# Moving the first batches' norms, turnings and the output projection forward, between attention and experts, and dropping a cast from the maxima

## The edit

1. The parts of the maxima: the first bf16 part is no longer made by a cast on VectorE. It is the upper half of each f32 word, read through a view, and only the subtraction for the second part stays.
2. The norms of batches 0 to 2 move into the last two attention units. VectorE takes an inverse square root in integer and multiply steps (three Newton steps) instead of ScalarE's square root, and scales batches 0 to 2 alone; batches 0 and 1 are turned by TensorE and copied out by VectorE inside the last unit.
3. TensorE projects the first tile right behind the last values, then the others; batch 2 is turned behind tile 3, batch 3 behind the layer definitions, just ahead of tiles 12 to 15. GpSimd keeps one half of the scaling of batch 3.
4. Three of eight W3 and b3 are loaded inside the last four units; four W1 come first behind the loop, then the slots, and five W3 follow the second gather of rows. The rows of `sums` are stored by ScalarE's queue.
5. The W2 of odd tiles is copied into `vbuf`, no longer into `x_all`.

```diff
-        mx = sb("mx", [P, 2, 2, 2, KB], F32)
-        mparts = sb("mparts", [P, 2, 2, 2, 2, KB], BF16)
+        mx = sb("mx", [P, 2, 2, 2, 2 * KB], F32)
+        mparts = mx[:, :, :, :, :].rearrange("p r s q n -> p (r s q n)").bitcast(BF16).rearrange(
+            "p (r s q n w) -> p r s q n w", r=2, s=2, q=2, w=2)[:, :, :, :, :, 1]
...
             def max_parts(i, r):
-                dve.tensor_copy(mp[:, :, 0], m).then_inc(mx_step, 1)
-                dve.wait_ge(mx_step, 4 * i + r + 1)
-                dve.tensor_tensor(mp[:, :, 1], m, mp[:, :, 0], ALU.subtract).then_inc(mp_ready, 1)
+                dve.tensor_tensor(mp[:, :, 1], mx[:, r % 2, :, 0, :], mp[:, :, 0], ALU.subtract
+                                  ).then_inc(mp_ready, 1)
...
# SyncE, in the last four units
+                if tail and r > 0:
+                    load_w3(NE - 4 + r)
+                if tail and r == 3:
+                    sp.wait_ge(v_ready, 9)
+                    sp.dma_start(b3_all, b3...).then_inc(b3_in, 16)
# SyncE, behind the loop
-            for e in range(NE):
-                sp.dma_start(w3v[:, e, :, :], W3[e]...).then_inc(w3_in, 16)
-                if e >= NE - late_experts:
-                    sp.dma_start(w1v[:, e], W1[e]...).then_inc(w3_in, 16)
-            sp.dma_start(b3_all, b3...).then_inc(b3_in, 16)
-            for b in range(B):
-                sp.wait_ge(proj_read, KB * (b + 1))
-                sp.dma_start(sums[b * T:(b + 1) * T]..., x_all[:, b * KB:(b + 1) * KB, :]).then_inc(sums_in, 16)
+            for e in range(NE - late_experts, NE):
+                sp.dma_start(w1v[:, e], W1[e]...).then_inc(w1_late, 16)
+            for k in range(4):
+                sp.wait_ge(scattered[k], 16 * (UNITS // 4))
+            sp.dma_start(slot_sb[:, :, :], slot_rows...).then_inc(slots_in, 16)
+            sp.wait_ge(gathered[1], 16)
+            for e in range(FREE_EXPERT):          # 5
+                load_w3(e)
...
# GpSimd
             pool.wait_ge(idx_ready, 1)
-            for j in range(4):
-                gather(j)
+            gather(0)
+            gather(1)
+            pool.wait_ge(norms_ready, 1)
+            scale_pair(pool, B - 1, 1, 1.0).then_inc(scaled_last[1], 1)
+            gather(2)
+            gather(3)
...
# VectorE, inside the last two units
+            def early_norms():
+                n = B - 1
+                x, y, h = rms[:, 0:n, :], rinv[:, 0:n, :], ssq_b[:, 0:n]
+                dve.wait_ge(ssq_done, HG * n + 1)
+                e.then_wait(dve.tensor_scalar(x, h, 1.0 / VD, EPS, ALU.mult, ALU.add))
+                ... (two integer steps, one scaling)
+                for _ in range(3):
+                    e.then_wait(dve.tensor_tensor(h, y, y, ALU.mult))
+                    e.then_wait(dve.tensor_tensor(h, h, x, ALU.mult))
+                    e.then_wait(dve.scalar_tensor_tensor(out=y, in0=h, scalar=1.5, in1=y, op0=ALU.add, op1=ALU.mult))
+                for b in range(2):
+                    for k in range(KC):
+                        scale_pair(dve, b, k, c).then_inc(scaled, 1)
+            def turn_early():
+                for k in range(KC):
+                    scale_pair(dve, 2, k, c).then_inc(scaled, 1)
+                dve.wait_ge(v_ready, 13)
+                for b in range(2):
+                    dve.wait_ge(dT_ps, b + 1)
+                    for k in range(KC):
+                        dve.tensor_copy(dT[b][:, k, :], bank[2 * b + k][:, :]).then_inc(dT_early, 1)
...
                         normalize(i, r)
+                    if tail and r == 2 and g == N_AT:
+                        early_norms()
+                    if tail and r == 3 and g == N_AT:
+                        turn_early()
...
# VectorE, behind the loop: batch 3's norms stand between the sums of tiles 3 to 6; then
+            copy_w(0, 0, e[0]); copy_w(0, 1, e[1])
+            dve.wait_ge(sums_lo, 16 * 3)
+            copy_w(1, 0, e[0])
+            add_projected(12)
+            add_projected(13)
+            copy_w(1, 1, e[1])
+            add_projected(14)
+            add_projected(15)
...
# TensorE, in the last unit, in two of the places where scores stood
+                    if what == "A" and tail and r == 3:
+                        batch = next(turns)              # None, 0, None, 1, None, None
+                        if batch is not None:
+                            turn_differences(batch)
# TensorE, behind the loop
+            pe.transpose(bank[4][:, 0:2 * NE * HC], b12[:, :], ...).then_inc(b12T_ps, 1)
+            project(0)
             turn_rows(UNITS // 4, 0)
+            for tt in range(1, 4):
+                project(tt)
+            turn_differences(2)
+            for tt in range(4, 12):
+                project(tt)
...
+            turn_differences(3)
+            for tt in range(12, TT):
+                project(tt)
             turn_x(0, 0)
             turn_x(0, 1)
             layer1(0, 0)
             layer1(0, 1)
+            pe.wait_ge(proj_read, TT)
+            pe.wait_ge(w3_in, 16 * NE)
```

More of the change, by code:

```diff
@@ L226, in build @@
         rinv = sb("rinv", [P, B, HG * KB * 4], F32)
+        table = sb("table", [P, 1], F32)
         xg = sb("xg", [P, 2, D], F32)
@@ L238, in build @@
         w1_now = [v[:, :, :].rearrange("p k n -> p (k n)") for v in (outT, dT_b)]
-        w2_now = x_all[:, :, :].rearrange("p t d -> p (t d)")[:, 0:2 * HC * H].rearrange(
-            "p (q n) -> p q n", q=2)
+        w2_now = (x_all[:, :, :].rearrange("p t d -> p (t d)")[:, 0:HC * H], vbuf[:, NE * D:NE * D + HC * H])
+        assert NE * D + HC * H <= v_words
         token_i = sb("token_i", [P, NT + 1], I32)
@@ L296, in build @@
         rms_ready = sem("rms_ready")
-        dn_ready = [sem("dn_ready0"), sem("dn_ready1")]
+        scaled = sem("scaled")
+        scaled_last = [sem("scaled_last0"), sem("scaled_last1")]
         dT_ps = sem("dT_ps")
-        dT_ready = sem("dT_ready")
+        dT_early = sem("dT_early")
+        dT_late = sem("dT_late")
         proj_ps = sem("proj_ps")
         proj_read = sem("proj_read")
+        w1_late = sem("w1_late")
         w3_in = sem("w3_in")
@@ L317, in build @@
         rows_free = sem("rows_free")
-        sums_in = sem("sums_in")
+        sums_lo = sem("sums_lo")
+        sums_hi = sem("sums_hi")
         pool_on = sem("pool_on")
@@ L326, in build @@
         out_saved = sem("out_saved")
-        dT = (outT, dT_b)
+        dT_v = vbuf[:, NE * D:NE * D + KC * T].rearrange("p (k n) -> p k n", k=KC)
+        assert KC * T == 2 * KB * 4 * 32 and NE * D + KC * T <= 12 * KB * 4 * VW
+        dT = (dT_b, dT_v) + 2 * (vbuf[:, v_words:].rearrange("p (k n) -> p k n", k=KC),)
         xv = x.rearrange("b (k p) d -> b p k d", p=P)
@@ L392, in expert_of, with scale_pair, project_bank @@
             return eng.value_load(col, min_val=0, max_val=NE - 1)
-        def scale_pair(eng, b, k):
+        def scale_pair(eng, b, k, c):
             d = d_all[:, 1 + b * HG // 2 + k].rearrange("p t s (h e) -> p (t s h) e", e=VD)
-            return eng.tensor_tensor(d, d, rinv[:, b, k * 8 * KB:(k + 1) * 8 * KB].unsqueeze(2).to_broadcast(
-                [P, 8 * KB, VD]), ALU.mult)
+            r = rinv[:, b, k * 8 * KB:(k + 1) * 8 * KB].unsqueeze(2).to_broadcast([P, 8 * KB, VD])
+            if c == 1.0:
+                return eng.tensor_tensor(d, d, r, ALU.mult)
+            return eng.scalar_tensor_tensor(out=d, in0=d, scalar=c, in1=r, op0=ALU.mult, op1=ALU.mult)
+        def project_bank(tt):
+            return bank[(6, 5 if tt < 8 else 7)[tt % 2]]
         def row(v, j):
@@ L454, in _, with load_w3 @@
             assert UNITS // 4 == NE == (NE - late_experts) * KC and HC % 2 == 0
+            w3v = w3_sb.rearrange("p (e k n) -> p e k n", e=NE, k=HC)
+            FREE_EXPERT = NE - 3
+            assert FREE_EXPERT * HC * D >= pt_at[KB]
+            def load_w3(e):
+                sp.dma_start(w3v[:, e, :, :], W3[e].rearrange("(k p) n -> p k n", p=P)).then_inc(w3_in, 16)
             def load_weights(i, r):
@@ L503, in step @@
                 load_weights(i, r)
+                if tail and r > 0:
+                    load_w3(NE - 4 + r)
+                if tail and r == 3:
+                    sp.wait_ge(v_ready, 9)
+                    sp.dma_start(b3_all, b3.rearrange("e n -> (e n)").rearrange("(o n) -> o n", o=1).broadcast_to(
+                        [P, NE * D])).then_inc(b3_in, 16)
             unit_loop(sp, step)
@@ L663, in _ @@
             unit_loop(pool, step)
[L666 to L674, removed]
+            difference(UNITS // 4, 0)
+            mean_parts(UNITS // 4, 0)
             pool.wait_ge(slots_in, 16)
@@ L691, in add_rows @@
                     pool.sem_inc(rows_free, 1)
+                else:
+                    pool.wait_ge(sums_lo, 16 * 3)
+                    pool.wait_ge(sums_hi, 16 * 2)
                 pool.wait_ge(y_biased, j + 1)
@@ L803, in _, with copy_dT, save_sums @@
             unit_loop(act, step)
-            act.wait_ge(ssq_ready, 1)
```

(135 more changed lines are left out.)

23 lines of the change are left out of this document (8 added, 15 removed).

## What the kernel has to compute

```python
# x: (4, 512, 256); 16 heads, head size 8 (values 16); 8 experts, 2 per token, hidden 512
xn = layernorm(x)
# differential attention
q1, k1, q2, k2, v = split(xn @ Wqkv)
A1 = causal_softmax_attention(q1, k1, v); A2 = causal_softmax_attention(q2, k2, v)
diff = A1 - lam * A2
diff = (1 - LAMBDA_INIT) * diff / sqrt(mean(diff * diff, -1) + EPS)     # for each head
attn = diff.reshape(4, 512, 256) @ Wproj
# mixture of experts, the two best of eight for each token
topv, topi = top_k(softmax(xn @ Wg + bg), 2)
h = gelu(xn @ W1[e] + b1[e]); h = gelu(h @ W2[e] + b2[e]); y = h @ W3[e] + b3[e]
out = x + attn + sum_over_chosen_e(topv * y)
```

## Baseline

| | us |
|---|---|
| median of 3 runs | 668.36 (667.23 to 670.89) |
| profiled execution, its own time | 669.07 |
| its span in the profile | 667.3 |
| PE busy | 597.2 (89%) |
| DVE busy | 403.9 (61%) |
| ACT busy | 340.3 (51%) |
| POOL busy | 325.1 (49%) |

### Its profile

How to read it: one execution, slowest core, us unless ns; L and a number is a source line. 1 busy time by engine, 2 the same in 40 slices (tenths; PEclk the granted TensorE clock), 3 DMA queues, 4 the chain that set the end, 5 groups by cost and what they waited for, 6 DMA issues and landing times.

```text
span 667.3 us, 17477 instructions
## 1 busy us (share of the span) xinstructions
PE 597.2 (89%) x5531; PEld 429.2 (64%) x5532; DVE 403.9 (61%) x688; ACT 340.3 (51%) x861; POOL 325.1 (49%) x473
## 2 busy tenths in 40 slices
PE   0899569999999999999768999999999999999991
PEld 0455324444444444444247999999999999999990
DVE  4575879999999999999275333344333334433320
ACT  1333248888888888887811443333334333343430
POOL 5233127666776677666752143444344344433321
PEclk9999859999999999999969999999999999999997
DMA  6569733333332424233197022122212212222114
GB/s 200 173 206 298 248 94 96 81 97 98 99 111 64 123 77 126 80 101 96 34 340 264 17 33 38 31 39 41 38 31 33 38 31 39 39 39 31 24 24 141
DMA packets 56790, 63.73 MB, mean 95 GB/s; under 512 B 8248, under 2 KB 48904, under 8 KB 56608
## 3 DMA queue, kind: packets, MB, share of 16 engines
q1 hardware_dynamic: 46944, 52.71, 25.3%
q0 software_dynamic: 8736, 10.43, 9.6%
q10 hardware_dynamic: 1088, 0.32, 0.2%
HBM read 40.87 MB, written 24.32 MB: 98 GB/s over the span
## 4 chain that ended last, share of the span: by engine, by line
PE 65%; DVE 16%; issue 5%; DMA 5%; ACT 3%; SPq 2%; ACTq 1%; DVEq 1%; POOLq 0%; POOL 0%
PE pair L1326 31%; DVE mx L903 10%; PE bank L1348 10%; PE bank L1222 6%; PE bank L1210 4%; PE pair L1159 3%; PE bank L1179 3%; PE pair L1306 2%; ACT shared L785 2%; PE bank L1231 2%; PE pair L1165 1%; DMA wproj_sb<-in_L_attn_Wproj 1%; PE bank L1319 1%; DMA k_stack<-big 1%; DMA sums<-d_all,token_i 1%
## 5 line engine op out<-in xcount | busy, mean ns | idle before, releaser
L785 ACT ACTIVATE shared<-bank 128x512 f32<-128x512 f32 (+2 forms) x384 | 180.6, 522 | 31.3 <-PE bank L1210 27.4
L903 DVE TENSOR_REDUCE mx<-pair 128x4 f32<-128x512 f32 (+2 forms) x192 | 191.9, 1041 | 5.8 <-PE pair L1165 3.5
L833 ACT ACTIVATE d_all<-pair,b12T 128x128 f32<-128x128 f32 x312 | 88.9, 368 | 151.1 <-PE pair L1326 151.1
L1326 PE MATMUL pair<-d_all,x_all 128*128 128x128 f32 x1248 | 145.7, 275 | 0.6 <-ACT d_all L833 0.6
L1326 PEld LDWEIGHTS pair<-d_all,x_all 128*128 128x128 f32 x1248 | 142.4, 192 | 0.9 <-ACT d_all L833 0.8
L693 POOL DMA_INDIRECT sums<-d_all,token_i x39 | 62.2, 1594 | 156.7 <-DVE d_all L1100 99.4
L644 POOL TENSOR_SCALAR_AFFINE_SELECT shared<-shared 128x512 f32<-128x512 f32 x128 | 81.1, 633 | 59.0 <-ACT shared L785 54.6
L1222 PE MATMUL bank<-shared,vbuf 128*32 128x512 f32 (+3 forms) x1024 | 89.9, 445 | 1.9 <-DVE a L1035 0.2
L1100 DVE SCALAR_TENSOR_TENSOR d_all<-vbuf,slot_sb,d_all 128x256 f32<-128x256 f32 x39 | 18.9, 485 | 119.7 <-ACT d_all L840 119.7
L1159 PE MATMUL pair<-big 48*128 48x384 bf16 (+3 forms) x512 | 68.6, 306 | 9.6 <-DVE mx L903 5.9
L1348 PE MATMUL bank<-shared,d_all 128*128 x312 | 73.7, 380 | 1.4 <-ACT d_all L833 1.4
(11 more groups left out here) (155 smaller groups left out, 660.4 us busy)
## 6 DMA issues: line engine op xcount, KB each, us to landing
big<-in_L_ffn_W SPq DMA_DIRECT2D x20, 512.0 KB, 3.7
big<-q_stack SPq DMA_DIRECT2D x64, 96.0 KB, 2.4
big<-k_stack SPq DMA_DIRECT2D x64, 96.0 KB, 2.4
shared<-in_L_ffn_W SPq DMA_DIRECT2D x8, 512.0 KB, 7.6
q_stack<-big SPq DMA_DIRECT2D x8, 384.0 KB, 3.3
k_stack<-big SPq DMA_DIRECT2D x8, 384.0 KB, 3.4
x_all<-in_L_attn_x SPq DMA_DIRECT2D x4, 512.0 KB, 9.0
q_stack<-big SPq DMA_DIRECT2D x8, 256.0 KB, 3.3
```

The costliest lines, as they stand in the source:

```text
L785: act.activation(pt[kb][:, 2 * h + c0:2 * h + c0 + heads, :], src, ACT.Exp, scale=SCALE).then_inc(exp_done, 1)
L833: ins = act.activation(hT[layer][:, q, c, :], bank[2 * layer + q][:, c * P:(c + 1) * P], ACT.Gelu, bias=b12T[:, bass.ds((layer * NE + e) * ...
L903: dve.tensor_reduce(mx[:, r % 2, :, c0:c0 + heads, t], src, X, ALU.max).then_inc(s_read, 1)
L1326: mm = pe.matmul(o[:, c * P:(c + 1) * P], w[:, k * H + c * P:k * H + (c + 1) * P], rows[:, k, :], start=(k == 0), stop=(k == chunks - 1))
```

## Expected

The prediction took VectorE as full in the attention loop, with TensorE close to its limit, and the norms' chain and DMA as bounding the middle. It summed 668.4 - 6 - 12.5 + 1 = 651 us, range 642 to 659.

## Timing with the edit

New time over old: 0.9879, so faster.

| | before | after |
|---|---|---|
| median, us | 668.2 (667.23 to 670.89, 4 runs) | 660.18 (658.35 to 662.11, 4 runs) |
| ratio, 95% interval | | 0.9879 (0.9858 to 0.9899) |
| span of the profile, us | 667.3 | 658.4 |

The change makes the kernel 8.0 us faster, 1.2%. The forecast was 651 us with 642 to 659: right in direction, with about half of the forecast gain.

What follows compares the result with a forecast made beforehand.

Steps and rivals of the forecast that it cites:

- The last units: Last attention units: early norms on VectorE hold the last unit's turning by about 1 us, a loss.
- some 7 us: Last attention units: VectorE's time for the early norms, put at some 7 us.
- The loop: Attention loop: removing the cast frees VectorE, but TensorE is close to its own limit, so 6 us less.
- up to 15 us over the loop: Attention loop: VectorE work that goes with the cast, 0.5 x 30 = 15 us at most.
- The middle: Behind the loop to the first layer 2: starts near 358 rather than 370.5 us, 12.5 us less.
- the forecast's 355: Middle: batch 3's four tiles end near 351 us and layer 1 of the experts comes near 355.
- the 14 us for the projection: Middle: TensorE's projection work, 32 matmuls at 0.45 us each, 14 us.
- layer 2 start when W3 lands: Middle: W3 waits for the second gather and lands near 358 us, and layer 2 starts then.

## Afterwards

### Why the forecast of 651 us was too low

The main cause of the measured 8.0 us: the middle, from the last attention values to the first layer 2, fell from 38.6 to 28.2 us, because the first batches are turned early and the projection starts at 333.2 instead of 342.9 us, and because W3 and b3 are partly loaded early, which alone is worth 5 us there; the loop gave some 3 to 4 us more; and the last two units took back 5.3 us (in the profile 10.4 + 4.1 - 5.3, less 0.3 in the expert loop, 8.9 us of the span). The forecast had 12.5, 6 and 1 us for these three. All three missed to the same side, and the last units by most. What of the middle's 10.4 us the early turnings give by themselves was not measured by a run of its own.

**The last units (forecast +1 us, measured +5.3): the failed step.** The forecast counted "some 7 us" of VectorE's early norms, with no row behind the number, and let them hold the last unit by about 1 us. Three things were overlooked. The first is order. The timeline of the changed kernel in the last two units:

```profile
317.05 0.25 DVE L1079 TENSOR_SCALAR rms<-ssq 128x192 f32<-128x192 f32 x1
...
318.84 0.36 DVE L1085 TENSOR_TENSOR ssq<-rinv 128x192 f32<-128x192 f32 x1
319.23 0.67 DVE L1086 TENSOR_TENSOR ssq<-ssq,rms 128x192 f32<-128x192 f32 x1
...
324.28 2.50 DVE L411 SCALAR_TENSOR_TENSOR d_all<-d_all,rinv 128x512 f32<-128x512 f32 x4
325.03 1.62 PE L1337 MATMUL pair<-ident,d_all 128*128 128x128 f32 x8 [2.69 <-DVE d_all L411]
326.19 1.08 POOL L667 TENSOR_SCALAR_AFFINE_SELECT shared<-shared 128x512 f32<-128x512 f32 x1 [2.17 <-DMA slot_rows<-pair_now,at_now]
...
327.83 0.42 DVE L1068 TENSOR_TENSOR a<-bank,rsum 128x256 f32<-128x256 f32 x1
...
329.84 1.07 PE L1288 MATMUL bank<-shared,vbuf 128*32 128x512 f32 x8
```

The thirteen small steps and four scalings run from 317.05 to 326.78 us, 9.7 us and not 7. Equal operations take 0.36 us or about twice that, the latter beside GpSimd. TensorE runs in program order, and the turning of batch 0 stands ahead of the last unit's own work. So TensorE waits 2.69 us for VectorE; then the turning, the rows of the unit before, the last unit's scores and the turning of batch 1 follow on it without a gap, and the last unit's values start at 329.84 us, 15.1 us behind the last subtraction of the maxima (314.74 us). In the kernel before they started 9.7 us behind the last cast (318.85 us):

```profile
328.56 1.06 PE L1222 MATMUL bank<-shared,vbuf 128*32 128x512 f32 x8
```

With one Newton step in place of three the last units took 15.9 us instead of 18.4.

The second is DMA. The change loads W3 and b3 in these units, and GpSimd waits for each scatter of slots before it makes the next masks. Scatters landed in a median of 2.2 us over the whole loop before (2.1 to 4.2); the two of the changed kernel that the masks of the last two units wait for took 3.3 and 5.1 us, and 2.1 to 2.3 us once these loads were moved behind the loop. The Trainium skill, "Trainium Kernel Development and Optimization", Key Constraints, says that DMAs from the SyncE, ScalarE and GpSimd queues all run on the same 16 DMA engines and interleave; the trace agrees with it, as the slow scatters of GpSimd's queue go with loads on SyncE's. Alone, this hardly shows, since VectorE's steps and TensorE's turnings end later still. With one Newton step and these loads moved behind the loop, the last units took 14.0 us, close to the 13.0 before the change. With three steps and the loads moved they took 19.3 us. So the steps hold first and the scatter second: 2.5 us came back with the steps shortened, another 1.9 with the loads away (one profile each).

The third is TensorE's clock. In the changed kernel TensorE idled for 2.7 us up to 325.03 us, and from 325.7 to 329.0 us, where the turnings and the last unit's scores stand, the granted clock was 0.50, which is the 1.2 GHz level:

```profile
325.74:328.96 3.22, 3.22 (x15) 2.56 (x16) 2.42 (x6) 0.87 (x2) 1.08 (x1) 0.50 0.00 0
```

In the kernel that differs only in the expert loop (layer 2 put ahead of the next turning) the clock was 0.50 earlier, from 318.2 to 324.7 us, and 0.98 from there on; TensorE began to turn batch 0 10.6 us behind the last subtraction (10.3 in the changed kernel), but the last units took 17.15 us instead of 18.37. So some 1.2 us of the 5.3 hang on where the clock falls, an estimate from one profile of each; the run with one Newton step had a clock of 1.00 all through, so about as much of its 2.5 us may be the clock's.

What makes the clock fall stays open. Beside the fall in the changed kernel, and in the kernels with the early work in another order, with W3 not waiting for the gather, and with the loads moved back and three Newton steps, TensorE idled for 2.7 to 3.3 us. In the run with one Newton step and no wait for the scatter, and in the one with layer 2 ahead, it fell with no idle time above 0.6 us in the 5 us before. With one Newton step, with and without the loads, it did not fall, though TensorE idled for 1.8 us in the first of them.

**The loop (forecast -6 us; with the cast alone taken out of the kernel before it took 666.37 us beside 668.76, by the ratio 2.5 us less, interval 1.0 to 4.1).** The forecast took the cast's 0.41 to 0.65 us as time that goes, up to 15 us over the loop, and cut it to 6 for TensorE's sake. Both numbers were too high, and the trace of the kernel before already had the reason. GpSimd and VectorE there, at the head of a unit:

```profile
145.75 0.73 POOL L616 TENSOR_TENSOR d_all<-a 128x256 f32 x1
145.78 0.75 DVE L910 CAST mparts<-mx 128x16 bf16<-128x16 f32 x1
```

and in the changed kernel:

```profile
144.52 0.74 POOL L639 TENSOR_TENSOR d_all<-a 128x256 f32 x1
144.55 0.76 DVE L944 TENSOR_TENSOR mx<-mx 128x16 bf16<-128x16 f32 x1
...
151.90 0.18 DVE L944 TENSOR_TENSOR mx<-mx 128x16 bf16<-128x16 f32 x1
...
152.61 0.69 DVE L937 TENSOR_REDUCE mx<-pair 128x4 f32<-128x512 f32 x1 [0.53 <-PE pair L1231]
```

The cast was not 0.75 us of work: it took 0.17 us where GpSimd left it alone, and in the rows above it started 0.03 us behind a two-input operation of GpSimd and ended with it. When the cast goes, the subtraction inherits the wait. Over the loop, cast and subtraction took 14.8 + 9.0 = 23.8 us, and the subtraction alone now takes 14.2, so 9.6 us went and not 14.8. The Trainium skill, "SBUF — State Buffer", Who interferes with whom, states that a VectorE instruction with two SBUF inputs contends with a GpSimd instruction that reads SBUF, that a cast can also take the shared ports, and that the one which comes second is blocked for the whole of the first; the pair of 0.74 and 0.76 us agrees with it. Where nothing blocks the subtraction, VectorE waits 0.53 us for TensorE's next scores: its idle time ahead of the reductions rose from 5.8 to 12.1 us, so 6.3 of the 9.6 us came back as waiting and about 3 stayed. A unit of the steady loop went from 7.49 to 7.40 us, about 3 us over 32 units.

**The middle (forecast -12.5 us, measured -10.4): right in kind.** Layer 1 of the experts started at 355.5 us, near the forecast's 355, in part by luck: the 14 us for the projection multiply its 32 matmuls by the 0.45 us of a row at half the clock (0.50 from 342.92 to 346.54 us in the kernel before), but the trace holds two records for each matmul. The changed kernel's 64 records keep TensorE busy for 15.9 us at a clock of 1.00, so the two errors nearly cancelled. The forecast let layer 2 start when W3 lands, 26 us behind the last values; it started 28.2 us behind them. W3 had landed by then (last issue 348.8 us, longest landing 9.5 us, so by about 358.3), but one thing stood behind it:

```profile
355.13 0.99 POOL L698 DMA_INDIRECT xg<-xn_rows,token_i  x1 [9.37 <-PE bank L1397]
...
361.03 0.44 PE L1397 MATMUL bank<-ident,xg 128*128 128x128 f32 x2 [1.71 <-DMA xg<-xn_rows,token_i]
```

TensorE turns the rows of the third gather ahead of its first layer 2, and that gather, issued at 355.13 us, took 5.9 us, 2.8 more than the 3.1 us median of the gathers around it. With layer 2 put ahead of that turning the middle took 25.85 us, close to the forecast, and the expert loop stayed at 297.1 us. Two more parts of the change were measured: W3 and b3 loaded in the last units are worth 5 us of the middle (33.1 and 33.2 us with these loads behind the loop, one run of each of two kernels), and the wait of W3 for the gather costs nothing (28.7 us without it).

One difference in the middle had not been counted. Before, TensorE idled behind the loop, and its granted clock was 0.67 up to 347 us, and 0.53 again in the first 16 matmuls of layer 1; these took 3.63 us, and the first eight projection matmuls 3.62 us. After, the clock is 1.00, and the same take 2.05 and 2.16 us (1.13 + 1.03). How much of the 10.4 us this makes is not shown. In the chain of waits of the kernel before layer 1 stands with its 3.63 us, but VectorE's norms end as late as the first projection matmuls do (346.57 and 346.54 us), so an estimate is 1.6 us, from layer 1 alone, and not the 3.0 us of both.

### What to carry to other kernels

Work moved into an engine's idle time stands in its program order. Before counting it as free, look for the first instruction behind it that another engine waits for, and put the work behind that one, in every queue that it passes; then look at what else the stage waits for, a DMA above all. Here the new order alone gained nothing (660.76 us with the scaling put behind the last normalization and the turnings behind the values), since the masks then waited for the scatter and TensorE's clock fell to about one half. An operation whose time varies between units (0.17, 0.48, 0.75 us) was mostly a wait here, and whoever came next inherited the wait when it was removed; only its shortest time is a sure saving, and none where another engine sets the pace. When loads are moved into a quiet stretch, look at the small transfers there on which someone waits.

### What the runs showed of the hardware that I had not expected

- A scatter of 128 slots landed in a median of 2.2 us over the loop before, but took 3.3 and 5.1 us in the units into which 2.5 MB of loads on another queue had been moved, and 2.1 to 2.3 us there when the loads were moved away.
- Where TensorE had idled for 3.2 us its granted clock was 0.58 for 6 us, and eight matmuls took 1.93 us instead of 1.07; so a short wait near the end of a stage cost more than its own length.
- The clock also fell without such a wait: with the same program of the last units TensorE was busy for 4.86 of some 6 us ahead of 318 us in two profiles, and the clock then fell to 0.50 for 6.5 us in the one and stayed at 1.00 in the other. So stretches of two profiles should be compared with their clocks beside them.
- Before, with the stall behind the loop, TensorE had a clock of 0.67 there, and eight projection matmuls took 3.62 us; with the gap filled the clock was 1.00 and they took 2.16 us.
